# Score stacks laid on the two partition halves, with projections, their writes and the context copy moved in the schedule

## The chip, the cores and the metric

One core of one Trainium2 chip runs the whole program. The metric is the device time of one execution in microseconds (us); lower is better. TensorE is called PE here, VectorE DVE, ScalarE ACT, GpSimd POOL and SyncE SP.

## The reference, cut to what matters

The input x is 16 batches of 512 tokens with 256 features, in float32. The block is `x + LN(attn(LN(x)))`, followed by a mixture of experts in the same sandwich: 8 experts, each token goes to 2 of them.

```
xn    = LN(LN(x)) * gamma + beta
q,k,v = split(xn @ W_qkv.T + b_qkv)         # 16 heads of 16 features
probs = softmax(q @ k.T / 4)                # 512 x 512 for each head and batch
out   = x + (probs @ v) @ W_out.T + b_out
```

The change touches attention and the preparation of its weights alone.

## The kernel before, in words

There are five stages: `prepare_weights` (lines 47 to 231), `attention` (272 to 945), `route`, `experts` and `finish`. The last three are not touched.

Attention keeps all engines in one software pipeline. `iterations` (384) calls each engine's `body(b)` for b from -2 to 18. An iteration handles batch b, finishes batches b-1 to b-3 and prepares b+1 and b+2. On PE, ACT and DVE it has 16 steps, s = 4g + j, where g is one of 4 groups of 4 heads and j one of 4 blocks of 128 keys. Each step has 4 turns r. A turn of PE is (649 to 670): one matmul `sm` (659), the scores of a block of queries of a group that runs two groups ahead, whose row maxima DVE takes (936); one matmul `stp` (666), the transposed scores of head r for group g, of which ACT takes the exponential into `probs` (757); in turn 1 the context of the step before, four heads side by side in the columns of `cacc` (638), which is in float32 and is recorded as eight matmuls; in turn 3 the other products of the step, which the list `USES` (236) names: `zt` transposes the normalised input, `qk` are the q and k projections (6 matmuls of 512 columns each, in split precision), `v`, `out` (12 matmuls of 256 columns each), `mt` transposes the maxima, `cx` the context, `cn`, `xt`, `lg`, `ct` are small. They share 3 banks in rotation. ACT's and DVE's parts of these products stand in tables `extras` (738, 914) by step, and `turn_of` (264) sets the turn. `ctx` on ACT copies the four heads' context from `cacc` (700); the next group's first context matmul waits for it (636).

The maximum of each row is subtracted inside the `stp` matmul: `q_st` holds in rows 96 and 97 (`KR` to `KM`) the negated maxima in two parts, and `k_st` holds ones there. Rows 0 to 47 hold three parts of 16 features (high, high, low against high, low, high), and rows 48 to 95 are zeros, set once in `prepare_weights` (157, 201). So `sm` contracts 96 rows and `stp` 98, both from partition 0, and a group's 4 heads lie side by side in the free dimension.

The stacks travel through DRAM, and SP issues all of it in one queue (399 to 443). `write_qk(i, c)` waits until DVE has made the low parts of two projections (`free["qk"]`, 814) and writes 4 tiles of 256 KB. `stack(i, g)` waits for these writes and, by `st_full`, for the end of the old group in that place, then loads 6 pieces of 128 KB, each to 16 partitions. `max_rows(i, g)` waits for DVE's `mt` (791), writes the maxima to DRAM, waits for that write and loads them as two rows (m_in, 664). A body issues them in this order: maxima of group 1, stack 3, maxima 2, writes 0 and stacks 0 and 1 of the next batch, maxima 3, writes 1, stack 2 and maxima 0 of the next batch. PE needs stack 2 at step 0, stack 3 at step 4, stack 0 at step 8 and stack 1 at step 12, and the maxima of group g at step 4g.

## Time and profile before

| what | us |
|---|---|
| median of 3 runs (2270.01 to 2285.2) | 2273.55 |
| the profiled execution's own time | 2262.08 |
| its span, first to last instruction | 2260.3 |
| preparation, up to attention's first instruction | 25.4 |
| batch 0's first `stp` to batch 15's first `stp` (15 batches) | 92.4 to 1332.7 |
| last `stp` | 1395.0 |
| from there: routing, experts, finish | 865 |

The span is that of the one profiled execution. Its own time is 1.8 us above the span and 11.5 us below the median of the runs. Step lengths are counted here from the `stp` matmul of turn 0 to that of the next step; the profile's windows below are cut at these points.

### The profile page before, as it was taken

The numbers are of one execution on the slowest core, as the hardware profiler recorded it, in microseconds if no ns is written. First come the engines' busy times: TensorE is split into PE (matmuls) and PEld (weight loads), VectorE is DVE, ScalarE is ACT, GpSimd is POOL, SyncE is SP. The second block draws the span as 40 slices with busy tenths as digits, with TensorE's granted clock in tenths as the row PEclk, the third lists the DMA queues.
The fourth block names the chain that finished last, engine by engine and source line by source line (L and its number), as shares of the span: only waits on it lengthen the run. The fifth ranks groups of instructions, "written<-read, shape, count | busy, mean of one in ns | idle before, by whom it ended". The sixth has DMA issues, their size and how long they took to land. (4 is left out here: it accounts for less than half of the span.)

```text
span 2260.3 us, 41614 instructions
## 1 busy us (share of the span) xinstructions
PE 1830.4 (81%) x12055; PEld 1254.3 (55%) x12055; DVE 1364.6 (60%) x2853; ACT 1129.9 (50%) x1955; POOL 808.4 (36%) x1109
## 2 busy tenths in 40 slices
PE   2878789898998998999899897205999999999900
PEld 1434355555555555555555554204999999999900
DVE  5666777777777877877777774244333333333356
ACT  2245456555655655655555555034555555555523
POOL 5010111314323422332331333522444444444458
PEclk9789899999989989989989999557999999999955
DMA  5454545455355444444534531146222222222177
GB/s 183 81 148 118 125 91 131 88 115 122 86 114 103 104 99 99 127 76 99 139 77 111 117 80 31 36 159 210 65 65 68 66 64 65 65 68 66 59 231 261
DMA packets 158225, 237.91 MB, mean 105 GB/s; under 512 B 42384, under 2 KB 87312, under 8 KB 157840
## 3 DMA queue, kind: packets, MB, share of 16 engines
q1 hardware_dynamic: 109472, 127.36, 26.0%
q0 software_dynamic: 31600, 87.85, 12.6%
q10 hardware_dynamic: 17024, 20.97, 2.8%
q8 instruction: 81, 1.33, 0.3%
q14 instruction: 48, 0.39, 0.1%
HBM read 147.37 MB, written 88.74 MB: 104 GB/s over the span
## 5 line engine op out<-in xcount | busy, mean ns | idle before, releaser
L757 ACT ACTIVATE a_probs<-stp 128x512 f32<-128x512 f32 x1024 | 576.2, 597 | 584.2 <-PE stp L666 580.1
L936 DVE TENSOR_REDUCE a_mx<-sm 128x1 f32<-128x512 f32 x1024 | 686.0, 684 | 287.5 <-PE sm L659 283.1
L659 PE MATMUL sm<-k_st,q_st 96*128 96x512 f32 x1024 | 485.8, 477 | 107.4 <-DMA k_st<-qk_d 77.4
L659 PEld LDWEIGHTS sm<-k_st,q_st 96*128 96x128 f32 x1024 | 205.0, 200 | 424.7 <-issue 180.6
L666 PE MATMUL stp<-q_st,k_st 98*128 98x512 f32 x1024 | 425.6, 417 | 4.9 <-DMA q_st<-mt_d 3.4
L638 PE MATMUL cacc<-a_probs,v_aug 128*32 128x512 f32 x2048 | 298.7, 657 | 43.2 <-ACT a_ctx_t L700 41.9
L1340 DVE SCALAR_TENSOR_TENSOR e_h<-ps_u,u_scale,e_sg 128x512 f32<-128x512 f32 x144 | 108.1, 751 | 329.9 <-PE ps_u L1251 329.9
L1213 POOL DMA_INDIRECT pair_d<-e_yw,e_pair x144 | 141.9, 985 | 285.3 <-ACT e_yw L1316 259.9
L666 PEld LDWEIGHTS stp<-q_st,k_st 98*128 98x128 f32 x1024 | 205.5, 201 | 38.6 <-ACT a_probs L757 11.1
L451 POOL TENSOR_SCALAR a_rs<-a_st 128x4 f32<-128x4 f32 x48 | 10.9, 227 | 523.2 <-DVE a_st L774 523.2
L1205 POOL DMA_INDIRECT e_xg<-xn_d,e_pair x144 | 139.4, 968 | 95.9 <-DMA e_pair<-table_d 52.4
L1249 PE MATMUL ps_g<-e_x_t,we_hi 128*128 128x256 f16 x576 | 157.6, 274 | 1.2 <-ACT e_x_t L1300 1.2
L1250 PE MATMUL ps_g<-e_x_t,we_hi 128*128 128x256 f16 x576 | 157.6, 274 | 0.0
L1251 PE MATMUL ps_g<-e_x_t,we_lo 128*128 128x256 f16 x576 | 157.6, 274 | 0.0
L1262 PE MATMUL ps_y<-we_hi,e_h_t 128*128 x576 | 157.0, 273 | 0.7 <-DVE e_h_t L1345 0.7
L1249 PE MATMUL ps_u<-e_x_t,we_hi 128*128 128x256 f16 x576 | 157.2, 273 | 0.0
L1250 PE MATMUL ps_u<-e_x_t,we_hi 128*128 128x256 f16 x576 | 157.2, 273 | 0.0
L1251 PE MATMUL ps_u<-e_x_t,we_lo 128*128 128x256 f16 x576 | 157.1, 273 | 0.0
L1264 PE MATMUL ps_y<-we_lo,e_h_t 128*128 x576 | 157.0, 273 | 0.0
L1263 PE MATMUL ps_y<-we_hi,e_h_t 128*128 x576 | 157.0, 273 | 0.0
L492 POOL DMA_INDIRECT table_d<-pay,a_row_i x128 | 126.9, 991 | 47.7 <-issue 34.1
L1345 DVE TENSOR_TENSOR e_h_t<-e_h,e_h_t 128x1024 f16<-128x1024 f32 x72 | 88.2, 1225 | 80.8 <-ACT e_h_t L1310 80.8
(218 smaller groups left out, 3145.9 us busy)
## 6 DMA issues: line engine op xcount, KB each, us to landing
q_st<-qk_d SPq DMA_DIRECT2D x192, 128.0 KB, 3.9
k_st<-qk_d SPq DMA_DIRECT2D x192, 128.0 KB, 5.5
qk_d<-a_qk_hi SPq DMA_DIRECT2D x64, 256.0 KB, 2.3
qk_d<-a_qk_lo SPq DMA_DIRECT2D x64, 256.0 KB, 2.7
f_acc<-pair_d SPq DMA_DIRECT2D x32, 512.0 KB, 6.3
y_d<-a_y POOLq DMA_DIRECT2D x16, 512.0 KB, 4.4
a_xp<-in_L_attn_hidden_states POOLq DMA_DIRECT2D x16, 512.0 KB, 5.6
a_yp<-y_d POOLq DMA_DIRECT2D x16, 512.0 KB, 6.3
```

The costliest lines, as they stand in the source:

```text
L638: last = te.matmul(cacc[32 * h:32 * h + 32, :], v_aug[:, jq, HG * gq + h, :], probs[:, jq % 2, h, :], start=(jq == 0), stop=(jq == 3), ski ...
L659: te.matmul(sm[r % 2][:], q_st[0:KR, ga, j, r * P:(r + 1) * P], k_st[0:KR, ga, j, :], start=True, stop=True).then_inc(sm_full, 1)
L666: te.matmul(stp[r % 2][:], k_st[0:KM, g, r, j * P:(j + 1) * P], q_st[0:KM, g, r, :], start=True, stop=True).then_inc(st_full, 1)
L757: sc.activation(probs[:, j % 2, r, :], stp[r % 2][:], ACT.Exp, scale=HD ** -0.5).then_inc(exp_done, 1)
L936: ve.reduce_max(mx[:, ga % 2, 4 * j + r:4 * j + r + 1], sm[r % 2][:], AX_X).then_inc(max_done[r % 2], 1)
L1213: pool.indirect_dma_start(pair_d, bass.IndirectOffsetOnAxis(ap=pair[:, k, s, 2:3], axis=0), yw[:, k % 4, s, :], None).then_inc(stored[k % ...
L1249: te.matmul(out, weight("hi", e, at, P), x_hi, start=(c == 0), stop=False)
L1250: te.matmul(out, weight("hi", e, at, P), x_lo, start=False, stop=False)
L1251: last = te.matmul(out, weight("lo", e, at, P), x_hi, start=False, stop=(c == 1))
L1262: te.matmul(out, hh_, weight("hi", e, at, 256), start=(c == 0), stop=False)
L1263: te.matmul(out, hl_, weight("hi", e, at, 256), start=False, stop=False)
L1264: last = te.matmul(out, hh_, weight("lo", e, at, 256), start=False, stop=(c == 3))
```

## The change

1. `q_st` and `k_st` become 128 partitions of 2 slots: head h of a group lies in half h % 2 (partitions 0 to 49 or 64 to 113) and slot h // 2. `KR` is 48 and `KM` 50, so that no zero rows are left. `sm` of turn r uses the half 1 - r % 2 and `stp` the half r % 2, so the two matmuls of a turn always use opposite halves. The order of the `sm` row blocks, and of the columns of `mx`, follows.
2. The weights are loaded permuted, so that a projection comes out with one head of each pair in each half. This takes 22 loads in the place of 6. The memsets of the two stacks (96 partitions x 8192 on DVE and POOL, 2 x 8192 on ACT) become two on DVE of 32 x 4096 in `k_st`.
3. Writes to DRAM are replicated: 12 of 128 KB for each c (all three parts, both halves) in the place of 4 of 256 KB. A stack load is 4 pieces of 48 partitions x 4 KB (192 KB) in the place of 6. The maxima are loaded by two DMAs in the place of one.
4. `ctx` on ACT moves from turn 0 of steps 1, 5, 9, 13 to turn 3 of steps 0, 4, 8, 12.
5. `zt` moves to steps 0 and 1 and the first two `qk` to steps 2 and 3 on PE, and ACT's and DVE's parts move with them.
6. On SP the writes are split by projection (`write_qk(i, c, k)`). Those of c = 0 and stack 0 of the next batch are issued ahead of maxima 2.

```diff
@@ -18,8 +18,10 @@
-KR = 96
+KR = 3 * HD
...
+HALF = 64
+SLOTS = HG // 2
...
@@ -92,12 +94,20 @@
-                    sp.dma_start(wq_in[:], w_qkv.rearrange("(t p) h -> p t h", p=P)).then_inc(loaded, 16)
+                    natural = w_qkv[0:4 * P, :].rearrange("(t s a d) h -> a s d t h", t=4, a=2, d=HD)
+                    for a in range(2):
+                        for slot in range(4):
+                            sp.dma_start(wq_in[a * HALF + slot:(a + 1) * HALF:4, 0:4, :], natural[a, slot]).then_inc(loaded, 16)
+                    sp.dma_start(wq_in[:, 4:6, :], w_qkv[4 * P:6 * P, :].rearrange("(t p) h -> p t h", p=P)).then_inc(loaded, 16)
...
-                    sp.dma_start(bq_col[:], b_qkv.rearrange("(c p) -> p c", p=P)).then_inc(loaded, 16)
+                    natural = b_qkv[0:4 * P].rearrange("(t s a d) -> a s d t", t=4, a=2, d=HD)
+                    for a in range(2):
+                        for slot in range(4):
+                            sp.dma_start(bq_col[a * HALF + slot:(a + 1) * HALF:4, 0:4], natural[a, slot]).then_inc(loaded, 16)
+                    sp.dma_start(bq_col[:, 4:6], b_qkv[4 * P:6 * P].rearrange("(c p) -> p c", p=P)).then_inc(loaded, 16)
...
@@ -154,15 +164,14 @@
-                nc.gpsimd.memset(W["k_st"][0:KR].bitcast(F32), 0.0).then_inc(ones_done, 1)
...
+                pool.wait_ge(ones_done, 2)
+                nc.gpsimd.memset(W["v_aug"][:, :, :, HD:HD + 1], 1.0).then_inc(ones_done, 1)
...
-                nc.gpsimd.memset(W["v_aug"][:, :, :, HD:HD + 1], 1.0).then_inc(ones_done, 1)
-                pool.wait_ge(ones_done, 4)
...
-                pe.wait_ge(loaded, 96)
+                pe.wait_ge(loaded, LOADED)
...
@@ -198,7 +204,8 @@
-                nc.vector.memset(W["q_st"][0:KR].bitcast(F32), 0.0).then_inc(stacks_set, 1)
+                for a in range(2):
+                    nc.vector.memset(W["k_st"][a * HALF + 32:a * HALF + HALF].bitcast(F32), 1.0).then_inc(stack_ones, 1)
...
@@ -229,16 +236,17 @@
+                dve.wait_ge(stack_ones, 2)
...
-    (0, "mt", 1, 0), (0, "v", 1, 0),
-    (1, "cx", 3, -1), (1, "zt", 0, 1),
-    (2, "zt", 1, 1),
-    (3, "qk", 0, 1), (3, "cn", 0, -1),
-    (4, "mt", 2, 0), (4, "qk", 1, 1), (4, "cn", 1, -1),
+    (0, "mt", 1, 0), (0, "v", 1, 0), (0, "zt", 0, 1),
+    (1, "cx", 3, -1), (1, "zt", 1, 1),
+    (2, "qk", 0, 1),
+    (3, "qk", 1, 1), (3, "cn", 0, -1),
+    (4, "mt", 2, 0), (4, "cn", 1, -1),
...
@@ -257,13 +265,16 @@
+STACK = 4 * 16
+WRITES = 12 * 16
+LOADED = (2 * 9 + 4) * 16
...
-    return 0 if kind == "ctx" else TURN[engine][n]
+    return 3 if kind == "ctx" else TURN[engine][n]
...
@@ -396,49 +407,56 @@
             def _(sp):
                 sp.dma_start(wr[:], router.rearrange("(c p) e -> p c e", p=P)).then_inc(wr_in, 16)
...
-                def write_qk(i, c):
-                    wait(sp, free["qk"], 4 * i + 2 * c + 2)
+                def write_qk(i, c, k):
+                    wait(sp, free["qk"], 4 * i + 2 * c + k + 1)
                     carry(sp, sp_passed)
-                    wait(sp, stack_in[2 * c], 96 * i)
-                    wait(sp, stack_in[2 * c + 1], 96 * i)
-                    for part, src in enumerate((qk_hi, qk_lo)):
-                        for k in range(2):
-                            sp.dma_start(qk_d[2 * k + part, c * P:(c + 1) * P, :], src[:, 2 * c + k, :].bitcast(F32)).then_inc(qk_w[c], 16)
+                    if k == 0:
+                        wait(sp, stack_in[2 * c], STACK * i)
+                        wait(sp, stack_in[2 * c + 1], STACK * i)
+                    for r, src in enumerate((qk_hi, qk_lo, qk_hi) if k else (qk_hi, qk_hi, qk_lo)):
+                        for a in range(2):
+                            sp.dma_start(qk_d[k, c, a, r], src[a * HALF:(a + 1) * HALF, 2 * c + k, :].bitcast(F32)).then_inc(qk_w[c], 16)
...
                 def stack(i, g, old):
...
                     c = g // 2
-                    wait(sp, qk_w[c], 64 * (i + 1))
+                    wait(sp, qk_w[c], WRITES * (i + 1))
                     carry(sp, sp_passed)
                     wait(sp, st_full, old)
-                    for st_, parts in ((q_st, (0, 0, 1)), (k_st, (2, 3, 2))):
-                        for r, part in enumerate(parts):
-                            src = qk_d[part, g * 64:(g + 1) * 64, :].rearrange("(h d) n -> d h n", d=HD)
-                            sp.dma_start(st_[r * HD:(r + 1) * HD, g, :, :].bitcast(F32), src).then_inc(stack_in[g], 16)
+                    for k, st_ in enumerate((q_st, k_st)):
+                        for a in range(2):
+                            src = qk_d[k, c, a].rearrange("r (d s) n -> (r d) (s n)", s=4)[:, g % 2 * 1024:(g % 2 + 1) * 1024]
+                            sp.dma_start(st_[a * HALF:a * HALF + KR, g, :, :].rearrange("p s n -> p (s n)").bitcast(F32), src).then_inc(stack_in[g], 16)
...
                 def max_rows(i, g, n):
...
                     wait(sp, free["mt"], n + 1)
-                    wait(sp, m_in[(g - 1) % 4], 16 * (i + (g > 0)))
+                    wait(sp, m_in[(g - 1) % 4], 32 * (i + (g > 0)))
                     sp.dma_start(mt_d.rearrange("r (k n) -> k r n", n=P), mt[:, g % 2, :, :].bitcast(F32)).then_inc(mt_w, 16)
                     wait(sp, mt_w, 16 * (n + 1))
-                    sp.dma_start(q_st[KR:KM, g, :, :].rearrange("r h n -> r (h n)").bitcast(F32), mt_d).then_inc(m_in[g], 16)
+                    for a in range(2):
+                        sp.dma_start(q_st[a * HALF + KR:a * HALF + KM, g, :, :].rearrange("p s n -> p (s n)").bitcast(F32),
+                                     mt_d[:, a * 1024:(a + 1) * 1024]).then_inc(m_in[g], 16)
...
                 def body(b):
                     n = 4 * b
                     if there(b, 0):
                         max_rows(b, 1, n + 1)
                         stack(b, 3, 64 * b)
+                    if there(b, 1):
+                        write_qk(b + 1, 0, 0)
+                        write_qk(b + 1, 0, 1)
+                        stack(b + 1, 0, 16 * (n + 1))
+                    if there(b, 0):
                         max_rows(b, 2, n + 2)
                     if there(b, 1):
-                        write_qk(b + 1, 0)
-                        stack(b + 1, 0, 16 * (n + 1))
                         stack(b + 1, 1, 16 * (n + 2))
                     if there(b, 0):
                         max_rows(b, 3, n + 3)
                     if there(b, 1):
-                        write_qk(b + 1, 1)
+                        write_qk(b + 1, 1, 0)
+                        write_qk(b + 1, 1, 1)
                         stack(b + 1, 2, 16 * (n + 3))
                         max_rows(b + 1, 0, n + 4)
                 iterations(sp, body)
@@ -654,16 +672,18 @@
-                                    wait(pe, stack_in[ga], 96 * (da + 1))
+                                    wait(pe, stack_in[ga], STACK * (da + 1))
...
-                                te.matmul(sm[r % 2][:], q_st[0:KR, ga, j, r * P:(r + 1) * P], k_st[0:KR, ga, j, :],
+                                slot, at, t = j // 2, HALF * (1 - r % 2), 2 * (j % 2) + r // 2
+                                te.matmul(sm[r % 2][:], q_st[at:at + KR, ga, slot, t * P:(t + 1) * P], k_st[at:at + KR, ga, slot, :],
...
-                                    wait(pe, m_in[g], 16 * (b + 1))
+                                    wait(pe, m_in[g], 32 * (b + 1))
...
-                                te.matmul(stp[r % 2][:], k_st[0:KM, g, r, j * P:(j + 1) * P], q_st[0:KM, g, r, :],
+                                at = HALF * (r % 2)
+                                te.matmul(stp[r % 2][:], k_st[at:at + KM, g, r // 2, j * P:(j + 1) * P], q_st[at:at + KM, g, r // 2, :],
...
@@ -736,10 +756,11 @@
                 extras = {
-                    0: [("v", 0, 0), ("probs", 0, -3)], 1: [("ctx", 3, -1), ("v", 1, 0)], 2: [("zt", 0, 1), ("xn_hi", 0, -2)],
-                    3: [("zt", 1, 1)], 4: [("qk", 0, 1), ("cn", 0, -1)], 5: [("ctx", 0, 0), ("qk", 1, 1), ("cn", 1, -1)],
-                    6: [("xt", 0, -2)], 9: [("ctx", 1, 0), ("xt", 1, -2)], 10: [("less", 0, -3)], 11: [("qk", 2, 1)],
-                    12: [("qk", 3, 1)], 13: [("ctx", 2, 0), ("lg", 0, -2)], 14: [("ct", 0, -3), ("z", 0, 2)],
+                    0: [("v", 0, 0), ("probs", 0, -3), ("ctx", 3, -1)], 1: [("v", 1, 0), ("zt", 0, 1)],
+                    2: [("zt", 1, 1), ("xn_hi", 0, -2)], 3: [("qk", 0, 1)], 4: [("qk", 1, 1), ("cn", 0, -1), ("ctx", 0, 0)],
+                    5: [("cn", 1, -1)],
+                    6: [("xt", 0, -2)], 8: [("ctx", 1, 0)], 9: [("xt", 1, -2)], 10: [("less", 0, -3)], 11: [("qk", 2, 1)],
+                    12: [("qk", 3, 1), ("ctx", 2, 0)], 13: [("lg", 0, -2)], 14: [("ct", 0, -3), ("z", 0, 2)],
...
@@ -912,9 +933,9 @@
-                    0: [("xn2", 0, -2)], 1: [("mt", 1, 0)], 2: [("cx", 3, -1), ("zt", 0, 1)],
-                    3: [("zt", 1, 1), ("xn_lo", 0, -2)], 4: [("qk", 0, 1), ("cn", 0, -1)],
-                    5: [("mt", 2, 0), ("qk", 1, 1), ("cn", 1, -1)], 6: [("cx", 0, 0)],
+                    0: [("xn2", 0, -2)], 1: [("mt", 1, 0), ("zt", 0, 1)], 2: [("cx", 3, -1), ("zt", 1, 1)],
+                    3: [("qk", 0, 1), ("xn_lo", 0, -2)], 4: [("qk", 1, 1), ("cn", 0, -1)],
+                    5: [("mt", 2, 0), ("cn", 1, -1)], 6: [("cx", 0, 0)],
...
@@ -933,7 +954,8 @@
-                                ve.reduce_max(mx[:, ga % 2, 4 * j + r:4 * j + r + 1], sm[r % 2][:], AX_X).then_inc(max_done[r % 2], 1)
+                                row = 8 * (1 - r % 2) + 4 * (j // 2) + 2 * (j % 2) + r // 2
+                                ve.reduce_max(mx[:, ga % 2, row:row + 1], sm[r % 2][:], AX_X).then_inc(max_done[r % 2], 1)
...
@@ -959,7 +981,7 @@
-        "q_st": sb("q_st", [KM, G, HG, 512], F32R), "k_st": sb("k_st", [KM, G, HG, 512], F32R),
+        "q_st": sb("q_st", [P, G, SLOTS, 512], F32R), "k_st": sb("k_st", [P, G, SLOTS, 512], F32R),
...
@@ -1476,7 +1498,7 @@
-    qk_d, mt_d = dram("qk_d", [4, H, S]), dram("mt_d", [2, HG * S])
+    qk_d, mt_d = dram("qk_d", [2, 2, 2, KR // HD, HALF, S]), dram("mt_d", [2, HG * S])
...

```

The changes left out are the new semaphore counts (`LOADED`, `STACK`, `WRITES`) in waits elsewhere, and the removed memset on ACT.

## Rows read from the trace of the kernel before

**Rows 1.** The page's busy tenths of PE in 40 slices of the span

```profile
PE   2878789898998998999899897205999999999900
```

**Rows 2.** Windows: seven batches (steps cut at `stp` of turn 0), then the last batch. Columns: us, busy (instructions) of PE, PEld, DVE, ACT, POOL, clock, DMA, GB/s

```profile
681.85:1253.21 571.36, 521.88 (x2746) 303.91 (x2745) 441.00 (x1037) 325.92 (x624) 187.14 (x312) 0.94 0.48 105
...
1332.73:1400.00 67.27, 57.88 (x330) 29.70 (x329) 39.26 (x109) 43.16 (x83) 24.02 (x40) 1.00 0.17 46
```

**Rows 3.** Waits in the same seven batches: total us, times, longest

```profile
PE sm L659 <- DMA k_st<-qk_d: 21.1, 7, 3.2
PE cacc L638 <- ACT a_ctx_t L700: 17.9, 26, 0.8
```

**Rows 4.** Windows: steps 3, 6, 7, 8, 15 of batch 10

```profile
938.67:944.34 5.67, 5.28 (x28) 3.11 (x27) 5.03 (x11) 3.18 (x6) 0.00 (x0) 1.00 0.63 131
...
954.79:959.30 4.51, 4.51 (x29) 3.02 (x28) 3.70 (x9) 2.66 (x5) 0.00 (x0) 1.00 0.62 233
959.30:967.45 8.15, 5.03 (x30) 3.29 (x29) 4.92 (x15) 2.17 (x4) 2.27 (x6) 0.89 1.04 137
967.45:973.32 5.87, 5.87 (x23) 2.90 (x22) 3.53 (x7) 2.38 (x4) 0.65 (x1) 0.57 0.71 79
...
1005.73:1009.15 3.42, 3.33 (x17) 1.55 (x16) 2.37 (x5) 1.93 (x4) 1.76 (x10) 1.00 0.01 2
```

**Rows 5.** Windows: step 8 of batch 3

```profile
400.88:404.51 3.63, 3.63 (x22) 2.04 (x21) 3.24 (x7) 2.13 (x4) 0.99 (x1) 1.00 1.01 121
```

**Rows 6.** Timeline of PE around step 15 of batch 10: start, us, instruction

```profile
1005.97 0.40 PE L659 MATMUL sm<-k_st,q_st 96*128 96x512 f32 x1
1006.21 0.40 PE L666 MATMUL stp<-q_st,k_st 98*128 98x512 f32 x1
1006.54 1.06 PE L638 MATMUL cacc<-a_probs,v_aug 128*32 128x512 f32 x8
1007.53 0.50 PE L659 MATMUL sm<-k_st,q_st 96*128 96x512 f32 x1
1007.87 0.40 PE L666 MATMUL stp<-q_st,k_st 98*128 98x512 f32 x1
```

**Rows 7.** The page's costliest groups: idle of the context matmuls in the whole run

```profile
L638 PE MATMUL cacc<-a_probs,v_aug 128*32 128x512 f32 x2048 | 298.7, 657 | 43.2 <-ACT a_ctx_t L700 41.9
```

**Rows 8.** Timeline of SP in batch 10: write, stack 0, then stack 2 and maxima

```profile
954.23 0.81 SPq L407 DMA_DIRECT2D qk_d<-a_qk_hi  x2
...
958.46 1.26 SPq L418 DMA_DIRECT2D q_st<-qk_d  x3
...
997.16 0.30 SPq L424 DMA_DIRECT2D mt_d<-a_mt  x1
1002.46 0.24 SPq L426 DMA_DIRECT2D q_st<-mt_d  x1
```

**Rows 9.** Line 424, the writes of the maxima, all 64: issue to landing

```profile
DMA to landing us min/median/max: 1.4/1.4/9.3
```

**Rows 10.** Waits in batches 0, 1 and 2

```profile
PE sm L659 <- DMA k_st<-qk_d: 25.8, 4, 11.4
```

**Rows 11.** Timeline of SP, DVE and POOL in the preparation

```profile
4.42 0.47 SPq L100 DMA_DIRECT2D bq_col<-in_L_attn_b_qkv  x1
...
11.78 1.73 DVE L212 TENSOR_TENSOR wbeta<-wq_in,beta_rows 128x1536 f32<-128x1536 f32 x1
...
23.85 0.42 DVE L230 TENSOR_TENSOR bo<-prep_bank,bo_rows 128x256 f32<-128x256 f32 x1 [2.23 <-PE prep_bank L179]
...
17.67 6.92 POOL L157 MEMSET k_st<- 96x8192 f32 x1
```

**Rows 12.** Timeline of PE in step 14 of batch 10, at the lower clock

```profile
1000.08 0.63 PE L659 MATMUL sm<-k_st,q_st 96*128 96x512 f32 x1
1000.50 0.63 PE L666 MATMUL stp<-q_st,k_st 98*128 98x512 f32 x1
...
1001.06 1.94 PE L638 MATMUL cacc<-a_probs,v_aug 128*32 128x512 f32 x8
```

More of the change, by code:

```diff
@@ L77, in prepare_weights @@
         bo_done = sem("w_bo_done")
-        ones_done, stacks_set = sem("w_ones_done"), sem("w_stacks_set")
+        ones_done, stack_ones = sem("w_ones_done"), sem("w_stack_ones")
         T = xn2_d.shape[0] - P
@@ L183, in _ @@
             def _(act):
-                act.wait_ge(zeros_ready, 1)
-                nc.scalar.activation(W["k_st"][KR:KM].rearrange("p g h n -> p (g h n)"), zeros[KR:KM, 0:1].to_broadcast([2, G * HG * 512]),
-                                     ACT.Copy, bias=1.0).then_inc(stacks_set, 1)
-                act.wait_ge(loaded, 96)
+                act.wait_ge(loaded, LOADED)
                 for n, (kind, o, c) in enumerate(jobs):
@@ L210, in _ @@
                 nc.vector.tensor_scalar(filler[:, :, :, 2], filler[:, :, :, 2], dest_first[:], None, ALU.add).then_inc(filler_step, 1)
-                dve.wait_ge(loaded, 96)
+                dve.wait_ge(loaded, LOADED)
                 nc.vector.tensor_tensor(wbeta[:], wq_in[:], beta_rows[:].unsqueeze(1).to_broadcast([P, 6, 256]), ALU.mult).then_inc(bias_step, 1)
@@ L688, in extra @@
                     elif kind == "qk":
-                        wait(act, qk_w[i // 2], 64 * d)
+                        wait(act, qk_w[i // 2], WRITES * d)
                         sc.activation(qk_hi[:, i, :], bank[:], ACT.Identity,
```

## The prediction

> **What bounds the kernel now.** I read the busy slices first. PE is near full from slice 2 to 24 (attention) and again in the experts [rows 1]. The change touches attention, 15 of whose batches take 1240 us, so I cut seven of these with windows: 571.36 us, or 81.6 us a batch [rows 2]. In them PE is recorded busy for 522 us and DVE for 441, 63.0 a batch. PE's records overlap and include latency, so what PE really needs is read from start to start. Around step 15, which has no product besides, `sm` to `stp` takes 0.24 us, `stp` to the context 0.33, the context to the next `sm` 0.99, and the `sm` behind it needs 0.34 to its `stp` [rows 6]. Such a step lasts 3.42 us, of which DVE works 2.37 [rows 4]. It is a ring: `sm`, two maxima on DVE, `sm` and `stp` of turn 1, context, `sm` again. Step 6 with 12 more matmuls lasts 4.51 and has PE busy throughout. Step 3 lasts 5.67 with DVE busy for 5.03 [rows 4].
>
> Two waits stand out. PE waits for stack 0 once a batch, 21.1 us in seven, and for the context copy, 17.9 us in 26 waits [rows 3]; over the whole run the copy costs 41.9 us in 64 groups [rows 7]. The stack comes late in step 7, which takes 8.15 us with PE busy for 5.03, and step 8 then runs at a mean clock of 0.57 and takes 5.87 [rows 4], where batch 3 needs 3.63 at 1.00 [rows 5]. So PE falls to its 1.2 GHz level after that idle stretch.
>
> **The stack's path.** Now the low part of `qk` 1 (step 5) is followed at 954.23 by the writes; the first stack issue is at 958.46 [rows 8], so the four writes land 2.5 us after their 1.7 us of issue. The stack is 3 us late at step 8, which without that would begin at 964.4. All six pieces of a stack go to partitions 0 to 47, 16 at a time. After the change `qk` 0 and 1 are one step (about 5 us) earlier and don't stand behind maxima 2. The writes grow from 4 to 12 issues and from 1 to 1.5 MB for each c. By the 0.81 us for two issues and 1.26 for three [rows 8], an issue costs 0.42, so 6 issues for `qk` 0 (2.5 us) fit in the step before `qk` 1 is ready, and 6 follow it, 0.8 more than the four of now. The stack has 4 issues for 6 and saves 0.8. So stack 0 lands a step earlier against step 8, where 3 us are missing. The wait goes: 21.1 / 7 = 3.0 us a batch. Step 8's slow clock behind it goes as well: up to 5.87 - 3.63 = 2.2, of which I take 1.3, since not every batch loses all.
>
> SP issues 52 DMAs a batch in the place of 40, 22 us of 82, and has room. The 1 MB more a batch is 12% on 105 GB/s [rows 2]; I price it at nothing because DMA engines are busy for half the time only, and PE and DVE read nothing from it directly. What is moved past is maxima 2: its write now stands behind stack 0. At the end of a batch such a place exists already: 997.16 to 1002.46, 5.3 us [rows 8] against 1.4 in the median [rows 9]. Counted back from step 8: `qk` 1 is ready about 3.5 steps of 4.2 us ahead, 14.7; less 2.5 + 2.5 for the writes and 1.7 for the stack's issues, 8.0; less 1.4 to 5.3 for the maxima's write, 6.6 to 2.7; less two loads of the rows, 0.8 and 1.4 to 2: 4.4 us ahead at best, 0.1 late at worst. It just fits; bounds 0 and 3 us a batch.
>
> **The context copy** runs right behind turn 3's exponential, ahead of the next step's first. The wait was 41.9 / 64 = 0.65 us each, 2.6 a batch. The copy (0.59 us) still runs, but in ACT's idle time (ACT works 47 of 82 us [rows 2]). Next late would be turn 3's exponential itself. I take 2.6, between 1.3 (half of it hides that exponential) and 3.2 (four of the longest, 0.8).
>
> **The two halves.** `sm` and `stp` of one turn use different rows of the array, so they can run side by side. No row shows two row halves at once. The nearest is the context: four column quarters, eight records of 0.6 us in 1.06 us [rows 6], and in the run 2048 x 657 ns in 298.7 us busy [rows 7]. So they overlap there. Bounds for a pair: nothing, and the whole 0.24 (0.34 behind a context). I take the whole, as the nearest row says. In a bare step only the pair in front of the context is on the ring: 0.25. In a step bound by PE all four are, 0.94, but the array now changes its division twice more, around the extra products. The price of a change is in 0.33 against 0.24 [rows 6]: 0.1 each. That leaves 0.75, and DVE's own ring (two maxima, the context, two maxima, with its extra work) stops it at about 0.6. Five steps at 0.6 and eleven at 0.25 are 5.8; DVE-bound steps such as 3, 7 and 12 give back 0.8, switches in other steps 1.0: 4.0 us a batch.
>
> The Trainium skill ("TensorEngine Tiling (Array Packing)", Key Properties) speaks against the change here: changing the tiling mode drains the engine, while tiles of one mode run in parallel. The row on the context agrees, with about 0.1 us at the step from `stp` to the context. By that rule with a longer drain, say twice as much, the 4.0 would be some 2.5.
>
> Moved `zt` and `qk` keep their number. Step 2 gets longer and step 4 shorter on PE; on DVE one low part moves from step 5 to step 1. The contraction of 48 for 96 rows changes no duration: 96 and 98 rows show the same 0.40.
>
> **Preparation.** It ends with POOL's memset of 6.92 us, done at 24.6, which goes; behind it DVE's last operation ends at 24.3 [rows 11]. SP's loads become 22 for 6. Sixteen more at 0.47 are 7.5 us; the last would be issued at 12.4 where it is at 4.9, and DVE began on the weights at 11.78, so it waits for them some 3 us. I take 2 us lost (0 to 4).
>
> **Sum.** 3.0 + 1.3 + 2.6 + 4.0 = 10.9 a batch. I take back 0.9 for new small waits, since DVE's 63.0 comes close: 10.0, so 71.6 us a batch. Times 15: 150. Batches 0 to 2 wait 25.8 us for the stack [rows 10] where the sum has 9; of the other 16.8 I take 11. The last batch has no scores of a next one in half its steps: 5. Minus 2: 164. From 2262.1 of the profiled execution this is 2098; the median stands 11.5 above it, so about 2110.
>
> **Rivals.**
> (a) The halves don't run side by side: 4.0 goes, 6.0 a batch stays, 90 + 14 = 104: 2170. For it: no row shows row halves in parallel. Against: the column quarters do.
> (b) The maxima of group 2 take the stack's place at step 8, 3 us late, and the clock falls behind them again: 10.0 - 4.3 = 5.7 a batch, 86 + 14 = 100: 2174. For it: the 5.3 us of rows 8. Against: shorter stack loads. With (a) together, 2230.
> (c) Slower: PE gets its work done in less time, so it rests more between, and the granted clock stays at 1.2 GHz for most of attention. At that level a pair takes 0.43 and the context 1.9 [rows 12]; a step is 4 x 0.43 + 1.9 + 0.3 and twice the extras' 1.1, 6.1 us, 97 a batch. It decides from the point where 71.6 + f x 25.4 passes 81.6, f = 0.39. At f = 0.6: 86.8, 78 us more over 15 batches, less 14: 2338. For it: the clock falls twice a batch now. Against: the last batch, which has half the `sm` matmuls, runs at 1.00 [rows 2]. The Trainium skill ("TensorE: Matmul & The Clock Gate", What's actually happening) says that the idle state is the throttled one and activity releases it; rows 4 agree for step 8.
> (d) The change moves DMA lateness to another stack and nothing is won: about 2270.
>
> **Chances.** Forecast 0.62 (its own range 2060 to 2165), (a) 0.13, (b) 0.13, (c) 0.08, (d) 0.04. A measurement of this kernel can tell about 1% from no change. Faster by over 1% is forecast, (a) and (b) less a little: 0.87; within 1% 0.05; slower 0.08. The range 2055 to 2215 takes in (a), (b) and their bounds. Its lower end is 68 us a batch (all pair gains, no slow clock), 54 us below the forecast.
>
> **What would show it.** Right: 64 `stp` in about 71.6 us; `sm` and `stp` of a turn starting within 0.1 us; no wait for `k_st` at step 8; no wait of `cacc` for `a_ctx_t`; DVE at 63 of 72 us. Wrong: starts still 0.24 apart (a); `stp` waiting for `q_st<-mt_d` (b); a granted clock in attention below 0.8 (c). If preparation ends after 29 us, that term was mis-sized.

## The result and the profile after

The changed kernel takes 2194.8 us (2192.4 to 2207.1) where the one before takes 2273.5: a ratio of 0.966 (0.962 to 0.971). That is 79 us less, just under half of the 164 that were predicted. The profiled execution took 2194.5 us with a span of 2192.6. From start to start of `stp`, a batch lasts 77.3 us (mean of batches 3 to 12) where it lasted 81.35 and 71.6 were predicted. The missing 5.7 us a batch are 86 us over 15 batches, so most of the miss lies in attention. The first `stp` starts 9 us later than before where 2 us were set aside, which is the next part. The part behind the last `stp` takes 865 us in both kernels. Each ratio below is taken over the executions within 1.5% of the fastest of their kernel.

The same seven batches as [rows 2], by windows, then single steps of batch 10: 2, 8, 9, 13 and 14 (columns as there):

```profile
652.86:1194.63 541.77, 490.71 (x2746) 244.19 (x2745) 447.78 (x1037) 325.98 (x624) 187.79 (x316) 0.90 0.49 124
892.90:898.64 5.74, 4.33 (x24) 1.96 (x23) 4.57 (x12) 3.65 (x7) 2.31 (x3) 1.00 0.48 118
923.71:927.48 3.77, 3.77 (x22) 1.59 (x22) 2.68 (x5) 2.55 (x5) 2.02 (x5) 0.75 0.81 192
927.48:932.60 5.12, 5.12 (x23) 1.91 (x22) 3.70 (x9) 2.77 (x6) 0.00 (x0) 0.51 0.01 3
945.93:952.53 6.60, 6.22 (x27) 2.92 (x26) 4.87 (x15) 2.37 (x5) 0.00 (x0) 0.51 0.71 170
952.53:960.00 7.47, 7.32 (x31) 3.93 (x30) 4.25 (x13) 3.97 (x9) 5.30 (x16) 0.52 0.66 196
```

DVE works as before (447.8 of 541.8 us). The granted clock is 0.90 where it was 0.94: the lower level takes 271 us of attention, 22%, against 173 us, 13%. In step 2, at full clock, neither PE nor DVE is busy throughout: something waits.

The waits in the same seven batches, beside [rows 3] (total us, times, longest):

```profile
PEld misc L32 <- DVE a_z_lo L828: 11.1, 7, 1.6
PE stp L686 <- DMA q_st<-mt_d: 10.7, 7, 1.7
PE misc L32 <- DVE a_z_lo L828: 8.0, 7, 1.1
PE sm L678 <- DMA k_st<-qk_d: 0.8, 1, 0.8
```

Both waits of [rows 3] are gone. The one for the stack fell from 21.1 us to 0.8, and that of `cacc` for the context copy isn't listed; over the whole run the idle time in front of `cacc` fell from the 43.2 us of [rows 7] to 1.3, by the page's group:

```profile
L656 PE MATMUL cacc<-a_probs,v_aug 128*32 128x512 f32 x2048 | 309.6, 680 | 1.3 <-ACT a_probs L778 1.2
```

Two new waits stand in their place. In step 2 `qk` 0 waits for the low part of `zt` 1, which DVE makes in turn 2 of the same step, behind `cx`. (The rows of PEld and PE are one wait seen twice.) In step 8 `stp` waits for the maxima of group 2: this is rival (b), at half of its 3 us (10.7 us in seven batches, 1.5 each).

The halves do run side by side, as PE's timeline of step 15 shows where [rows 6] had 0.24 us from `sm` to `stp`:

```profile
960.00 0.50 PE L678 MATMUL sm<-k_st,q_st 48*128 48x512 f32 x1
960.00 0.50 PE L686 MATMUL stp<-q_st,k_st 50*128 50x512 f32 x1
960.34 0.40 PE L678 MATMUL sm<-k_st,q_st 48*128 48x512 f32 x1
960.34 0.40 PE L686 MATMUL stp<-q_st,k_st 50*128 50x512 f32 x1
960.66 1.07 PE L656 MATMUL cacc<-a_probs,v_aug 128*32 128x512 f32 x8
```

SP's timeline shows the maxima's way. First the preparation's writes and stack (beside a load of 512 KB on ScalarE's queue; the transfer engines' share is 1.00 from 47.2 to 55.7 us), then stack 0 and maxima 2 of batch 10:

```profile
47.20 2.44 SPq L419 DMA_DIRECT2D qk_d<-a_qk_hi  x4
...
54.48 1.26 SPq L419 DMA_DIRECT2D qk_d<-a_qk_hi  x2
59.81 0.82 SPq L430 DMA_DIRECT2D q_st<-qk_d  x2
...
909.52 1.26 SPq L419 DMA_DIRECT2D qk_d<-a_qk_hi  x2
...
916.04 0.78 SPq L430 DMA_DIRECT2D q_st<-qk_d  x2
916.87 0.89 SPq L430 DMA_DIRECT2D k_st<-qk_d  x2
917.93 0.32 SPq L436 DMA_DIRECT2D mt_d<-a_mt  x1
921.84 0.53 SPq L439 DMA_DIRECT2D q_st<-mt_d  x2
```

An issue costs 0.61 us, not the 0.42 that the prediction took from [rows 8], and the stack goes out 4.1 us after the last of them ends in the preparation. In batch 10 it is 5.2 us (the issues end at 910.8). The prediction had 2.5, the 2.4 of the kernel before [rows 8]. The maxima's write waits behind it, and its load reaches `q_st` after step 8 should have begun. Whether the shape of the writes or their place in the batch makes them land late is told at e9.

### The profile page after: what moved, and what is told of

Its sections match the earlier page's. It is cut to its first block and busy times, and to the rows that moved or that the text cites. A ratio compares the mean times of both kernels' runs of the same rounds, so it can differ in the third digit from the quotient of the medians.

```text
span 2192.6 us, 41874 instructions
## 1 busy us (share of the span) xinstructions
PE 1765.3 (81%) x12055; PEld 1117.5 (51%) x12055; DVE 1375.5 (63%) x2854; ACT 1122.0 (51%) x1954; POOL 798.0 (36%) x1108
## 5 line engine op out<-in xcount | busy, mean ns | idle before, releaser
L678 PE MATMUL sm<-k_st,q_st 48*128 48x512 f32 x1024 | 476.9, 520 | 110.5 <-DVE a_mx L958 75.6
L686 PE MATMUL stp<-q_st,k_st 50*128 50x512 f32 x1024 | 463.8, 517 | 23.3 <-DMA q_st<-mt_d 20.8
L678 PEld LDWEIGHTS sm<-k_st,q_st 48*128 48x128 f32 x1024 | 190.2, 206 | 479.2 <-DVE a_mx L958 292.1
L656 PE MATMUL cacc<-a_probs,v_aug 128*32 128x512 f32 x2048 | 309.6, 680 | 1.3 <-ACT a_probs L778 1.2
L686 PEld LDWEIGHTS stp<-q_st,k_st 50*128 50x128 f32 x1024 | 184.3, 203 | 41.7 <-issue 19.0
L1227 POOL DMA_INDIRECT e_xg<-xn_d,e_pair x144 | 139.3, 968 | 96.7 <-DMA e_pair<-table_d 53.1
```

The costliest lines, as they stand in the source:

```text
L656: last = te.matmul(cacc[32 * h:32 * h + 32, :], v_aug[:, jq, HG * gq + h, :], probs[:, jq % 2, h, :], start=(jq == 0), stop=(jq == 3), ski ...
L678: te.matmul(sm[r % 2][:], q_st[at:at + KR, ga, slot, t * P:(t + 1) * P], k_st[at:at + KR, ga, slot, :], start=True, stop=True).then_inc(sm ...
L686: te.matmul(stp[r % 2][:], k_st[at:at + KM, g, r // 2, j * P:(j + 1) * P], q_st[at:at + KM, g, r // 2, :], start=True, stop=True).then_inc ...
```

## The experiments

Theory A: the overlap is real and worth what was predicted, and several small losses took the rest. Theory B: DVE's ring sets the batch and the overlap is worth next to nothing. Theory C: less work for PE lowers its granted clock. Batches are means of batches 3 to 12; "low share" is the part of attention at the lower clock, in the one profiled execution. The kernel before ran beside each group of kernels, with medians of 2271 to 2280 us, and each ratio is to its own.

| kernel | edit | us | ratio | batch | low share |
|---|---|---|---|---|---|
| before | | 2273.5 | 1 | 81.35 | 13% |
| changed | | 2194.8 | 0.966 (0.962 to 0.971) | 77.3 | 22% |
| e1 | pairs in one half | 2431.8 | 1.071 (1.067 to 1.075) | 93.9 | 42% |
| e2 | context copy early | 2234.1 | 0.984 (0.977 to 0.991) | 79.0 | 22% |
| e3 | maxima 2 first | 2166.0 | 0.954 (0.951 to 0.958) | 74.8 | 17% |
| e4 | `zt` 1 first | 2177.4 | 0.959 (0.955 to 0.963) | 75.4 | 20% |
| e5 | GpSimd's add in four | 2195.5 | 0.964 (0.960 to 0.968) | 76.5 | 22% |
| e6 | writes over 128 partitions | 3018.0 | 1.326 (1.322 to 1.331) | 128.3 | 52% |
| e7 | projections back | 2203.0 | 0.966 (0.962 to 0.970) | 77.8 | 22% |
| e8 | e3, e4, e5 together | 2157.9 | 0.950 (0.946 to 0.955) | 73.5 | 16% |
| e9 | order alone, 96 rows | 2235.3 | 0.979 (0.974 to 0.985) | 79.9 | 9% |
| e10 | e8, maxima 2 in two pieces | 2150.7 | 0.943 (0.937 to 0.949) | 73.3 | 18% |
| e11 | `stp` over 64 rows | 2190.2 | 0.960 (0.955 to 0.965) | 77.6 | 18% |
| e12 | e1, `stp` over 64 rows | 2386.3 | 1.031 (1.021 to 1.041) | 94.9 | 46% |
| e13 | e9, `sm` over 64 rows | 2587.5 | 1.134 (1.131 to 1.138) | 103.2 | 35% |
| e14 | e9, `sm` over 32 rows | 3062.7 | 1.345 by medians | 129.8 | 76% |
| e15 | e10, `stp` over 64 rows | 2156.7 | 0.946 (0.943 to 0.950) | 74.1 | 18% |

**e1: both matmuls of a turn in the same half.**

```diff
-slot, at, t = j // 2, HALF * (1 - r % 2), 2 * (j % 2) + r // 2
+slot, at, t = j // 2, HALF * (r // 2), 2 * (j % 2) + r % 2
...
-at = HALF * (r % 2)
+at = HALF * (r // 2)
```

> Same layout, but both matmuls of a turn use the same half (turns 0 and 1 half 0, turns 2 and 3 half 1), so no pair can run side by side. Theory A (the overlap is real and worth what the prediction said, other small losses ate the rest): starts 0.24 us apart again, batch 77.4 -> 81.4 us, 2195 -> about 2255. Theory B (DVE's ring sets the batch, the overlap brings next to nothing): 2190 to 2205. Theory C (the shorter PE work lowers the granted clock): the clock in the seven batches goes back from 0.90 to 0.94 and the time is no higher than 2195.

It took 237 us more than the changed kernel, which no theory had. The part that A speaks of can be separated from the clock. Over the 13 batches 2 to 14 of one run, a line through length against time at the lower clock gives the length of a batch with none: 78.0 us before, 72.5 changed, 76.5 here. So side by side is worth 4.0 us at the upper clock, as predicted, and B falls. (The ends of these lines are good to some 0.8 us in the changed kernel, 0.6 here and 0.2 before.) The other 13 us are low clock: each us at it adds some 0.3 to 0.4 us to a batch in every kernel, and here it lasts 39.5 us a batch (593 in 15 batches) where the changed kernel has 17 (258). C as first put falls too, since PE had more to do here and not less. e9 and e11 to e14 take this up.

**e2: the context copy back in turn 0.** ACT's place, and with it the list of extras:

```diff
-    return 3 if kind == "ctx" else TURN[engine][n]
+    return 0 if kind == "ctx" else TURN[engine][n]
```

> The context copy alone goes back to turn 0 of the next step. Theory A: a wait of cacc for a_ctx_t of 0.65 us comes back four times a batch, +2.6 us a batch, about 2234. Theory B: the copy was hidden in part or in full by other work, 2195 to 2210.

39 us by the medians, 2.6 for each of 15 batches, which is the term of the prediction. The profiled executions differ by less: 31 us from the first to the last batch's start (2.1 each), 1.7 in the means of batches 3 to 12. The wait of `cacc` for the copy is back, with 36.4 us in the whole run.

**e3: maxima 2 ahead of stack 0.**

```diff
                         write_qk(b + 1, 0, 1)
-                        stack(b + 1, 0, 16 * (n + 1))
                     if there(b, 0):
                         max_rows(b, 2, n + 2)
                     if there(b, 1):
+                        stack(b + 1, 0, 16 * (n + 1))
```

> SP issues the maxima of group 2 ahead of stack 0 (still behind the writes of c = 0). Theory A: stp at step 8 no longer waits for q_st<-mt_d (10.7 + 12.9 us in seven batches, 1.7 to 3.4 a batch), and the low clock behind it goes too, 1 us: 2150 to 2170. Theory B: stack 0 or DVE is late in its place, 2190 to 2200.

29 us less, and the wait for `q_st<-mt_d` is gone. Steps 8 and 9 stayed at the upper clock in 9 and 11 of twelve batches, in the changed kernel in 4 and 4. So the order of stack and maxima costs 2.5 us a batch, with the lower clock that follows the wait.

**e4: `zt` 1 ahead of `cx` on DVE, and ACT's `xn_hi` in turn 3.**

```diff
-2: [("cx", 3, -1), ("zt", 1, 1)],
+2: [("zt", 1, 1), ("cx", 3, -1)],
...
-    return 3 if kind == "ctx" else TURN[engine][n]
+    return 3 if kind in ("ctx", "xn_hi") else TURN[engine][n]
```

> In step 2 DVE makes the low part of zt 1 in turn 1, ahead of cx, and ACT's 1.07 us copy xn_hi goes to turn 3. Theory A (qk 0 waits in step 2 for that low part, step 2 takes 5.74 us): step 2 becomes about 4.2 us, 1.5 x 15 = 22 us less, about 2172. Theory B: the time shows up in step 3, about 2195.

17 us less, 1.2 for each of 15 batches (1.9 by the means of batches 3 to 12). Step 2 takes 4.85 us for 5.74, and its wait falls from 8.0 to 1.7 us in seven batches. The edit moves two things, DVE's low part and ACT's copy, and doesn't tell them apart.

**e5: GpSimd's bias add in four instructions.** It is described below, with the hardware.

```diff
-nc.gpsimd.tensor_tensor(yp[:], yp[:], W["bo"][:].unsqueeze(1).to_broadcast([P, 4, 256]), ALU.add)
+for t in range(4):
+    nc.gpsimd.tensor_tensor(yp[:, t, :], yp[:, t, :], W["bo"][:], ALU.add)
```

> GpSimd's add of the bias to yp (one instruction over 4x256 columns, 2.37 us) becomes four of 256 columns. In the changed kernel 13 small VectorE operations of steps 5 and 6 that take 0.18 us alone last 0.5 to 2.1 us and end when that add ends (17.3 us too much in all). Theory A (VectorE's operation is held by GpSimd's while both are in a tensor_tensor, and that is one of the small losses): the long ones last at most 0.8 us, and the time falls by 5 to 15 us to 2180 to 2190. Theory B (VectorE's ring sets the batch): the same fall or more, 2170 to 2185. Rival D (the long ones are something else, or lie off the path): the long ones stay, or go and the time stays within 5 us of 2195.

The long VectorE operations went, and the time stayed (rival D): they lie off the path.

**e6: six writes of 256 KB for twelve of 128.**

```diff
-for a in range(2):
-    sp.dma_start(qk_d[k, c, a, r], src[a * HALF:(a + 1) * HALF, 2 * c + k, :]...)
+sp.dma_start(qk_d[k, c, :, r], src[:, 2 * c + k, :]...)
```

> The scratch writes go out as 6 of 256 KB over 128 partitions a pair of projections, not 12 of 128 KB over 64; all else is the changed kernel's. Theory A: the issues halve (12 of 0.60 to 0.64 us become 6), stack 0 and the maxima of group 2 go out 2 to 4 us sooner, the wait of the score matmul of step 8 for q_st (10.7 us in seven batches) goes to below 2, 20 us of the run: 2170 to 2180. If the bytes and not the issues set the time (the transfer share is 0.95 at 235 to 241 GB/s in that stretch): the wait stays at 8 to 11, and the time at 2190 to 2197. Theory B (ring): 2190 or above. Theory C says nothing of it.

3018 us, 823 more. SP's timeline of three of the writes, and the DMA view of 898 to 914 us:

```profile
894.06 3.95 SPq L418 DMA_DIRECT2D qk_d<-a_qk_lo  x1
898.22 4.64 SPq L418 DMA_DIRECT2D qk_d<-a_qk_hi  x1
902.90 5.04 SPq L418 DMA_DIRECT2D qk_d<-a_qk_lo  x1
```

```profile
DMA  1111111111111111111111111489999998311111
GB/s 51 51 51 51 51 51 46 51 51 51 51 51 51 51 51 51 51 51 51 51 51 51 51 51 61 133 266 328 297 328 318 348 348 302 128 56 61 41 61 41
```

The transfer engines are busy to a tenth, at 51 GB/s, for 10 us on end: 256 KB take 5.1 us, which is the issue's length. The kernel before wrote 256 KB over the same 128 partitions with issues of 0.4 us [rows 8]. What differs is the destination, which is now two blocks of 64 rows that lie apart. The Trainium skill ("DMA: Bandwidth & Descriptors", Why a DMA increments its semaphore by 16 and not by 1) says that a transfer is spread over as many engines, up to 16, as divide the outermost size on both sides. That would be 2 here; two of 16 is 0.125, and the digits of 1 agree. So the twelve small writes aren't waste: they keep 64 rows outermost.

**e7: the projections of `zt` and `qk` back at their old steps, all else as changed.**

```diff
-    (0, "mt", 1, 0), (0, "v", 1, 0), (0, "zt", 0, 1),
-    (1, "cx", 3, -1), (1, "zt", 1, 1),
-    (2, "qk", 0, 1),
-    (3, "qk", 1, 1), (3, "cn", 0, -1),
+    (0, "mt", 1, 0), (0, "v", 1, 0),
+    (1, "cx", 3, -1), (1, "zt", 0, 1),
+    (2, "zt", 1, 1),
+    (3, "qk", 0, 1), (3, "cn", 0, -1),
...
```

> The projections of zt and qk go back to their steps of before; halves, slots, the late context copy and the order of SyncE's queue stay. Theory A: the wait of step 2 (qk 0 for VectorE's low part of zt 1) goes, worth 16 us of the run, but step 8 waits longer: qk's copies are one step later, so the writes, the stack and the maxima of group 2 all go out about 4 us later and the wait of 1.5 us a batch becomes 4 to 5. Steps 1 to 3 about 13.0 us together (13.95 changed, 14.0 before), steps 7 and 8 about 14 (10.3 changed, 12.9 before): 2205 to 2235. Rival (the move of the projections was no gain, only the overlap of the pairs was): 2180 to 2195.

8 us more by the medians, while the ratios are equal: no difference that can be told. Without the move PE waits for `k_st` again (10.6 us in seven batches, 0.8 in the changed kernel), and the wait of step 2 shrinks (from 8.0 to 1.6). So the move trades one wait for another and by itself wins nothing. SP's timeline of batch 10 has the last of the twelve writes and the stack behind them:

```profile
920.98 1.24 SPq L419 DMA_DIRECT2D qk_d<-a_qk_hi  x2
924.15 0.78 SPq L430 DMA_DIRECT2D q_st<-qk_d  x2
```

With the writes of the change at their old steps the stack goes out 1.9 us behind the last issue, where the changed kernel has 5.2.

**e8 and e10: the repairs together, then maxima 2 in two pieces.** e10's queue:

```diff
+                        max_out(b, 2, n + 2)     # mt -> mt_d
                         stack(b + 1, 0, 16 * (n + 1))
+                        max_back(2, n + 2)       # mt_d -> q_st
```

> Three repairs together: maxima of group 2 ahead of stack 0 (alone 29 us), VectorE's low part of zt 1 ahead of cx and ScalarE's xn_hi in turn 3 (alone 17 us), GpSimd's add in four. Theory A (the losses are apart from each other): they add, 2195 - 29 - 17 - 5 to 10 = 2139 to 2144, a batch of 72.5 to 73.5. Theory B (VectorE's ring sets the batch): 2160 to 2170, near the better of the two alone. Theory C (less idle time of TensorE is paid back by a lower granted clock): the low share of attention rises above the 22% of the changed kernel, and the time is 2150 to 2165.

> e8 with the maxima of group 2 in two pieces: their write ahead of stack 0, their load behind it. In e8 the first sm of the next batch waits 21.2 us for k_st in seven batches (3.0 a batch, step 7). Theory A: stack 0 goes out 1.5 us sooner and the load 1.5 us later, so that the wait falls to about 1.5 a batch and no wait for q_st comes back: 72.0 a batch, 2130 to 2145. Rival: the transfer share is at its top there, the stack lands no sooner, 2155 to 2160; or the load comes late and step 8 waits as in the changed kernel, 2165.

e8 saves 37 us where the parts alone add up to 46: 73.5 a batch, not additive. A wait for `k_st` is back, since stack 0 now stands last:

```profile
PE sm L679 <- DMA k_st<-qk_d: 9.9, 7, 2.2
```

(The expectation of e10 added this row to PEld's for the same wait and got twice too much.) In e10 the wait is 5.2 us and step 7 shrinks from 5.94 to 5.12 us, but the whole gains 7 us of the 13 to 28 expected, with overlapping intervals. e10 is the fastest version measured, by 44 us against the changed kernel.

**e9: the order of the change alone,** in the kernel before, with 96 and 98 rows and four writes: context copy in turn 3, `USES` and extras of the change, writes and stack 0 ahead of maxima 2.

> The kernel before (96 and 98 rows in a matmul, four 256 KB writes a pair) with the order of the change alone: context copy in turn 3, projections one step up, the writes and stack 0 ahead of the maxima of group 2. Steps of before and after in which TensorE stayed at its upper clock add up to 77.9 and about 72.0 us; the serial form of the halves (e1) gives 76.5 us when its batches are taken back to no low clock. Theory A (halves and order are two gains): a batch of about 77.5 to 78.5 here, the halves are worth 4 of the 5.9 and the order, less the waits of steps 2 and 8, the rest: 2215 to 2240, and the low clock takes no more than the 13% of before. Theory B (overlap of the pairs is worth next to nothing): 2190 to 2205. Theory C (a shorter batch lowers the clock): low share at or above 20%.

This splits the gain. The order is worth 2.1%, the halves (with their writes and loads) the other 1.3%. Mean steps of batches 2 to 13 in which the clock stayed at its upper level add up to 77.9 us before, 77.1 here and 71.6 changed (with step 14 from e2 and e3, 5.1, as the changed kernel never has it at that level; some other steps rest on few batches, step 8 here on one). So halves win 5.5 us a batch at the upper clock, 4.7 by lines as at e1, and only 2.6 in all; the rest goes to the lower clock, 118 us here and 271 changed.

The order wins 1.4 us a batch, less than the two waits of [rows 3], because both new waits are here too. That for the maxima is no shorter, although the writes have their old shape:

```profile
PE stp L668 <- DMA q_st<-mt_d: 12.9, 7, 2.0
```

```profile
934.03 1.51 SPq L407 DMA_DIRECT2D qk_d<-a_qk_lo  x2
941.53 1.26 SPq L418 DMA_DIRECT2D q_st<-qk_d  x3
944.37 0.30 SPq L424 DMA_DIRECT2D mt_d<-a_mt  x1
948.95 0.24 SPq L426 DMA_DIRECT2D q_st<-mt_d  x1
```

The stack goes out 6.0 us behind the last issue, where the kernel before has 2.4 with the same four writes [rows 8] (medians of batches 3 to 12: 6.1 and 2.4). Together with e7 this says that the place of the writes makes them land late, and not their shape: old shape at the new steps 6.1, new shape at the old steps 1.9. GpSimd issues three transfers of 512 KB, the last of them at 905.67 in batch 10 of the changed kernel, and the second six writes follow from 906.80; in the kernel before the four writes come 8 us behind them. That the two share the transfer engines is the likely reason, which no run tests by itself.

**e11 and e12: more rows.** `stp` over 64 rows of its half; rows 50 to 63 are zeros in `q_st`, by two more memsets in the preparation, and add nothing.

```diff
-te.matmul(stp[r % 2][:], k_st[at:at + KM, ...], q_st[at:at + KM, ...],
+te.matmul(stp[r % 2][:], k_st[at:at + HALF, ...], q_st[at:at + HALF, ...],
```

> The changed kernel with the stp matmul over all 64 rows of a half (rows 50 to 63 are zeros and ones and add nothing) instead of 50; its columns, its load and its place are the same. Low clock is 22% of attention in the changed kernel, 13% before; each us at it costs 0.3 us of a batch. Theory C2 (the rows that a matmul uses bear on the granted clock: half as many rows as before is why the clock fell): the low share goes down to some 18%, and the time by 10 to 20 us. Theory C3 (rows don't bear on it, idle time between the matmuls does): share and time stay at 21 to 23% and 2190 to 2200.

> The serial form of the halves (e1, low clock in 42% of attention) with the stp matmul over 64 rows as in e11. Theory C2: the low share falls below 35% and the time by 50 us or more, to 2380 or less. Theory C3: share and time within the spread of e1, 40 to 44% and 2410 to 2460.

e11's time is within the spread. Its clock is not: the granted clock of the whole span is 0.883 to 0.889 in its four executions, 0.868 to 0.876 in the changed kernel's and 0.868 to 0.878 in those of e4 and e5, which keep 50 rows as well. e12 is 45 us below e1 by the medians, just short of what was asked; its times reach from 2339 to 2449, and its profile is of the longest, with a share of 46% that no theory had. Its ratio, 1.031 (1.021 to 1.041), lies clear of e1's 1.071 (1.067 to 1.075). So both speak for C2 in direction, and neither for its size.

**e13 and e14: fewer rows,** in e9, which has no halves:

```diff
-te.matmul(sm[r % 2][:], q_st[0:KR, ...], k_st[0:KR, ...],
+te.matmul(sm[r % 2][:], q_st[0:64, ...], k_st[0:64, ...],   # e14: 0:32
```

> e9 (96 rows, serial, order of the change) with the sm matmul over its first 64 rows instead of 96: the row maxima then leave out the products of q's low with k's high part, which only shifts the exponent's offset. Columns, loads, places and waits are e9's. e9 had low clock in 9% of attention, the serial halves (48 and 50 rows) in 42%, with steps at the upper clock equally long (12: 5.16 and 5.17 us). Theory C2 (fewer rows in a matmul, longer at the low clock): the share rises to 12 to 25% and the time by 20 to 100 us, to 2255 to 2335. Theory C3 (rows don't bear on it, something else of e1 does, its 12 writes or its tiles' places): share 8 to 11% and 2225 to 2245.

> The same with sm over 32 rows (the products of the high parts alone decide the maxima). Mean of the two score matmuls 65 rows. Theory C2: more than with 64 rows: low share 20 to 40%, 2300 to 2420. Theory C3: share 8 to 11% and 2225 to 2245.

Both are far slower than either theory had. Two things came at once. Windows of e9, of e13 and of e14: the seven batches each, step 12 at the upper clock each, and in e14 step 12 at the lower one.

```profile
669.90:1227.20 557.30, 520.20 (x2745) 297.85 (x2745) 451.98 (x1037) 328.39 (x624) 187.47 (x316) 0.96 0.48 107
969.58:974.71 5.13, 5.13 (x34) 3.31 (x33) 4.69 (x12) 3.35 (x6) 2.39 (x1) 1.00 0.22 81
```

```profile
839.86:1564.93 725.07, 724.39 (x2745) 346.00 (x2745) 457.08 (x1036) 344.61 (x623) 184.34 (x313) 0.84 0.37 82
1017.26:1023.47 6.21, 6.21 (x35) 3.54 (x34) 4.70 (x10) 3.46 (x6) 2.36 (x1) 1.00 0.31 114
```

```profile
968.19:1924.65 956.46, 956.25 (x2746) 442.27 (x2745) 464.74 (x1036) 345.35 (x624) 189.74 (x319) 0.60 0.28 63
939.12:945.34 6.22, 6.22 (x35) 3.53 (x34) 4.71 (x10) 3.45 (x6) 2.36 (x1) 1.00 0.31 114
1456.42:1467.50 11.08, 11.08 (x34) 6.06 (x33) 4.80 (x10) 3.45 (x6) 0.00 (x0) 0.50 0.40 125
```

First, matmuls of 64 rows between ones of 98 cost more: step 12 takes 6.21 us for 5.13. PE's timelines of a bare step, e9 and then e13, show where:

```profile
985.94 0.40 PE L668 MATMUL stp<-q_st,k_st 98*128 98x512 f32 x1
986.18 0.40 PE L661 MATMUL sm<-k_st,q_st 96*128 96x512 f32 x1
986.41 0.39 PE L668 MATMUL stp<-q_st,k_st 98*128 98x512 f32 x1
```

```profile
734.39 0.50 PE L668 MATMUL stp<-q_st,k_st 98*128 98x512 f32 x1
734.83 0.50 PE L661 MATMUL sm<-k_st,q_st 64*128 64x512 f32 x1
735.26 0.50 PE L668 MATMUL stp<-q_st,k_st 98*128 98x512 f32 x1
```

0.43 us from start to start for 0.24: each change between 64 rows and 98 costs 0.19 us. Second, the clock. e13 and e14 differ only in 64 or 32 rows of `sm`. At the upper clock their steps are alike (6.21 and 6.22), PE is recorded busy for 99.9% or more in both, and yet the clock is 0.84 in one and 0.60 in the other. So the clock falls with the rows of `sm`, at the same pace of work. What the fewer rows change in the array may be their number or the division of the array that goes with it (32 or 64 rows); no run separates these two for `sm`, but e11 and e12 change the number alone, within a half, and there too the clock is higher with more rows. e1 beside e9 points the same way: step 12 takes 5.16 and 5.13 us at the upper clock, the clock of the seven batches is 0.79 and 0.96, and what differs is 48 rows for 96, with e1's places and writes. C2 holds in its direction; its sizes were too small here and too large for e11 and e15.

**e15: e10 with `stp` over 64 rows.** The edit of e11.

> e10 (three repairs, maxima of group 2 in two pieces: 2150.7) with the stp matmul over 64 rows as in e11, where it went with 5 us less and a low share of 17.5% against 22%. Theory C2: 5 to 15 us less than e10, 2135 to 2146, low share 12 to 17%. Theory C3: 2145 to 2157, share 16 to 20%.

6 us more than e10, within the spread, low share the same. 4 of the 6 lie ahead of attention, where the added memsets are: the first `stp` starts at 106.9 us for 102.7. Fourteen more rows in one of the two matmuls buy no time that can be told.

## Why the prediction was half right, step by step

Three steps failed in attention. The landing of the writes was carried over from another place in the batch, so "It just fits" did not hold (2.5 us a batch). DVE's low part of `zt` 1 had no term (1.2 to 1.9). And the rows of a matmul were taken to change nothing, where the halves cost 153 us more at the lower clock. The forecast's own range, 2060 to 2165, misses the 2194.8; the wide one takes it in because it was stretched for rivals (a) and (b), and of these (b) came in part and (a) not at all.

- **Stack wait, 3.0:** right, the wait went.
- **Context copy, 2.6:** right within the spread; e2 gives 1.7 to 2.6.
- **Pairs side by side, 4.0:** right at the upper clock (4.0 by e1, 4.7 to 5.5 by e9, which also holds the writes), wrong in what is kept. The halves bring 2.6 a batch, as 153 us more at the lower clock take the rest. The step that failed is "The contraction of 48 for 96 rows changes no duration": it changes none of a matmul, but it bears on the granted clock. Rival (c) had the right place but named rest between matmuls as the cause, and weighed it as all or nothing. In e13 and e14 PE is recorded busy for 99.9% and the clock falls all the same. The price of a change of division, 0.1, held: from `stp` to `cacc` the median is 0.42 us for 0.33.
- **"It just fits", the maxima of group 2 (taken as 0, bounds 0 and 3):** missed, 2.5 us a batch by e3. From the second projection's first write (906.80) the six issues take 4.0 us for 2.5, the landing 5.2 for 2.5, the stack's issues 1.9 for 1.7 and the maxima's write 3.9 (in the 1.4 to 5.3): the load is issued 1.9 us ahead of step 8, where 2.2 to 2.8 were needed, and step 8 is late already. Only the issue (0.61 for 0.42) belongs to the new shape of the writes. The landing belongs to their new place, a step earlier: it is 6.1 us with the old shape (e9), and the wait is there too.
- **Slow clock behind step 7, 1.3:** missed; the new wait of step 8 brings it back (step 9 at 0.51 above). It is within e3's 2.5.
- **"Moved `zt` and `qk` keep their number":** missed. No term stood for DVE's low part of `zt` 1, whose reader moved into the same step: 1.2 to 1.9 us a batch by e4, more than the 0.9 set aside for all new small waits.
- **Preparation, 2 (0 to 4):** mis-sized. Attention's first instruction starts at 29.7 us where it started at 25.4, past the 29 that the prediction named as the sign: PE's first matmul waits for the last bias load until 16.7 us, where it could start at 10.9. The first `stp` starts at 101.4 us where it started at 92.4, and from the first write to the first stack it is 12.6 us (above) where it was 5.1. In e9, with the loads and writes of before, `stp` starts at 96.7, and in e7, with those of the change and the old steps, at 95.5, so about half is the order's, for which no term stood.

The lines of e1 split the miss. A batch before is 78.0 us at the upper clock and 3.3 more for the lower; the terms take 8.7 and 1.3 off, which leaves 69.3 and 2.0. The changed kernel has 72.5 and 4.8. So some 3.2 of the missing us are at the upper clock, as much as the two new waits hold there (10.7 and 8.0 to 11.1 us in seven batches, 2.7 to 3.1 a batch), and 2.8 are the lower clock's. The lines are good to some 0.8 us, so the split is rough. With both waits repaired (e8) the lower clock still lasts 178 us in 15 batches, where e9 has 118 with its waits and no halves.

## What to carry to other kernels

Where a change moves a producer and its reader in lists of steps, walk both through every engine's order, turn by turn: both new waits could be read there. Price a DMA's issue by rows of its own shape and its landing by rows of its own place: the twelve writes land in 1.9 us at one step and in 5.2 a step earlier. Keep the outermost size of both sides large. When rows of the array are halved to pack two matmuls, count the gain at the upper clock and at the lower one, since the clock itself may answer.

## What the runs showed of the hardware

**The granted clock and the rows.** See e13 and e14: 0.84 and 0.60 at the same busy share and the same step lengths. Open stays why step 14 falls with halves (at the upper clock in none of twelve batches of the changed kernel, in 6 before and in all 12 of e9), and why step 13 falls in all of them (4, 2 and 3).

**The destination's outermost size.** See e6: 5.1 us for 256 KB at 51 GB/s.

**The same write at another step.** See e7 and e9: 1.9 and 5.2 us to the landing for one shape, 2.4 and 6.1 for the other.

**VectorE held by GpSimd.** An operation on 32 columns, 0.18 us alone, took 1.72 us beside GpSimd's add, and both end together. DVE, then POOL, in batch 10 of the changed kernel:

```profile
915.37 1.72 DVE L910 TENSOR_TENSOR a_pick<-a_pick,first 128x32 f32<-128x32 f32 x1
```

```profile
914.65 2.38 POOL L534 TENSOR_TENSOR a_yp<-a_yp,bo 128x1024 f32<-128x1024 f32 x1 [8.23 <-DMA a_yp<-y_d]
```

They end at 917.09 and 917.03. Thirteen such cost 17.3 us in the changed kernel, none in the one before, where the two met once. All thirteen end 0.05 us behind the add. With the add in four (e5) the longest is 0.78 us and the sum of the excess 3.6. The Trainium skill ("SBUF — State Buffer", SBUF: two separate sides) calls the port that both use an exclusive lock for a whole instruction, and the trace agrees.
